# Four step orders of a six-layer attention stage, laid out anew

**Profiler page.** How to read it: one execution, slowest core, us unless ns; L and a number is a source line. 1 busy time by engine, 2 the same in 40 slices (tenths; PEclk the granted TensorE clock), 3 DMA queues, 4 the chain that set the end, 5 groups by cost and what they waited for, 6 DMA issues and landing times.

```text
span 841.1 us, 24322 instructions; the slowest of 8 cores (836.1 to 841.1 us)
## 1 busy us (share of the span) xinstructions
PE 662.5 (79%) x9994; PEld 445.8 (53%) x10002; DVE 504.7 (60%) x1067; ACT 406.5 (48%) x726; POOL 416.3 (49%) x767
## 2 busy tenths in 40 slices
PE   3988588878887888888878878787866855888885
PEld 1766335555555555555546555555543732556663
DVE  2455456665766675857564858585634545567652
ACT  1455035555555464545554646464534512455652
POOL 2000175756665666666665757575603405466540
PEclk9999779999999999999998999999987966799998
DMA  7200321111132112411241115111103002000000
GB/s 141 75 2 2 104 61 42 34 47 34 41 127 79 33 42 89 117 33 41 81 125 32 41 31 168 32 43 34 40 3 100 1 0 82 2 1 1 2 2 13
DMA packets 29998, 41.53 MB, mean 49 GB/s; under 512 B 5656, under 2 KB 19008, under 8 KB 29120
## 3 DMA queue, kind: packets, MB, share of 16 engines
q1 hardware_dynamic: 29888, 39.98, 17.1%
HBM read 22.13 MB, written 0.26 MB: 27 GB/s over the span
## 4 chain that ended last, share of the span: by engine, by line
PE 49%; POOL 17%; DVE 13%; ACT 10%; issue 9%; SPq 1%; DMA 1%; POOLq 0%; ACTq 0%; DVEq 0%
PE proj L1128 11%; PE acc L1128 8%; PE sc L1128 8%; POOL rcs L576 6%; PE turn L1251 5%; PE ops L1128 5%; PE turn L1128 4%; POOL rcs L563 3%; PE turn L1350 2%; ACT region L668 2%; DVE ssq L929 2%; PE turn L1178 2%; PE turn L1299 2%; ACT oT L617 1%; DVE rcs L936 1%
## 5 line engine op out<-in xcount | busy, mean ns | idle before, releaser
L563 POOL TENSOR_TENSOR rcs<-rcs 128x512 f32<-128x512 f32 x112 | 142.2, 1272 | 144.1 <-DVE rcs L936 143.8
L1128 PE MATMUL proj<-wqkv,hT 128*128 128x512 f32 x336 | 183.9, 645 | 17.2 <-DVE rcs L936 6.0
L576 POOL TENSOR_TENSOR rcs<-rcs,inv 128x512 f32<-128x512 f32 x112 | 114.7, 1044 | 2.6
L668 ACT ACTIVATE region<-proj 128x512 f32<-128x512 f32 x112 | 66.8, 597 | 88.3 <-PE proj L1128 88.3
L929 DVE TENSOR_REDUCE ssq<-region 128x8 f32<-128x512 f32 x112 | 76.1, 680 | 35.7 <-ACT region L668 27.7
L1128 PEld LDWEIGHTS proj<-wqkv,hT 128*128 128x128 f32 x336 | 54.1, 197 | 59.7 <-issue 34.2
L1251 PE MATMUL turn<-ident,rcs 128*128 128x128 f32 x448 | 69.0, 285 | 16.2 <-POOL rcs L576 10.9
L935 DVE TENSOR_TENSOR rcs<-proj,rots 128x512 f32<-128x512 f32 x112 | 76.2, 680 | 0.0
L936 DVE TENSOR_TENSOR rcs<-proj,rots 128x512 f32<-128x512 f32 x112 | 76.2, 680 | 0.0
L1251 PEld LDWEIGHTS turn<-ident,rcs 128*128 128x128 f32 x448 | 51.6, 145 | 42.3 <-POOL rcs L576 29.0
L1128 PE MATMUL acc<-oT,wo 128*128 128x128 f32 x448 | 59.3, 287 | 17.8 <-ACT oT L617 17.4
(11 more groups left out here) (201 smaller groups left out, 1326.3 us busy)
## 6 DMA issues: line engine op xcount, KB each, us to landing
v_win<-v_tile SPq DMA_DIRECT2D x96, 130.0 KB, 2.4
wqkv<-in_L0f_wqkv SPq DMA_DIRECT2D x6, 1536.0 KB, 8.9
v_win<-v_tile SPq DMA_DIRECT2D x72, 65.0 KB, 2.1
wo<-in_L0f_wo SPq DMA_DIRECT2D x6, 512.0 KB, 10.2
w<-in_L0f_w SPq DMA_DIRECT2D x6, 341.0 KB
wqkv<-in_L1f_wqkv SPq DMA_DIRECT2D x2, 768.0 KB, 6.5
rows<-in_lb_rows SPq DMA_DIRECT2D x6, 128.0 KB, 3.4
w<-in_L0f_w SPq DMA_DIRECT2D x6, 128.0 KB
```

The costliest lines, as they stand in the source:

```text
L563: pool.tensor_tensor(rc[k % 4], rc[k % 4], rs[k % 4], ALU.add).then_inc(c.summed, 1)
L576: pool.tensor_tensor(v, v, f, ALU.mult).then_inc(c.roped, 1)
L668: act.activation(sq[k % 2], proj[(u * c.J + j) % 2][:], ACT.Square).then_inc(c.sq_ready, 1)
L1128: return pe.matmul(o, l, r, start=start, stop=stop, skip_group_check=True)
```

**Timings so far.**

- profiled execution: 842.88 us; span of the slowest core 841.1 us
- PE busy: 662.5 us (79%)
- PE weight loads busy: 445.8 us (53%)
- VectorE busy: 504.7 us (60%)
- ScalarE busy: 406.5 us (48%)
- GpSimd busy: 416.3 us (49%)
- granted TensorE clock, mean: 0.942
- chain that ended last: PE 49%, GpSimd 17%, VectorE 13%, ScalarE 10%, issue 9%
- 300 to 350 us: PE 42.87, VectorE 33.48, ScalarE 27.74, GpSimd 34.03 us busy, clock 1.00
- 550 to 600 us: PE 42.12, VectorE 36.18, ScalarE 27.39, GpSimd 31.25 us busy, clock 1.00

**Reference program.**

```python
x = L0_attn_x                                            # a core sees (2, 256, 128)
x = x + _L0_attn_ref(_layernorm(x), ...)                 # latent attention
x = x + _L0_ffn_ref(_layernorm(x), ...)                  # six layers; the changed stage ("lb")
x = x + _L1_attn_ref(_layernorm(x), ...)                 # state-space layer
x = x + _L1_ffn_ref(_layernorm(x), ...)                  # two layers ("ld")

def attn_layer(x, Wqkv, qs, ksc, Wo):                    # 16 heads of 64, window 32
    q, k, v = split(x @ Wqkv)
    q, k = l2norm(q) * qs, l2norm(k) * ksc
    q = q * cos * scale + rotate_half(q) * sin * scale   # k likewise, with 1 / scale
    out = local_attention(q, k, v)                       # softmax over 2 windows
    return out @ Wo
def ffn_layer(x, g, bln, W1, b1, W2, b2):
    xn = layernorm(x) * g + bln
    a, gate = split(xn @ W1 + b1)
    return a * gelu(gate) @ W2 + b2
for i in range(6):
    x = attn_layer(shift_tokens(x), ...) + x
    x = ffn_layer(shift_tokens(x), ...) + x
```

**Patch.** Only the four lists of the six-layer stage differ, and through the ages of the words the block for which a step is done in a given repeat. Every step is done once per block as before, by the same instructions, with the same buffers and semaphores.

```diff
@@ ORDER["lb"]
         "pe": """
-            Q1.5'' P0.0'' Q0.0' V0.0'' P0.1'' R1.0'' Q0.1' R1.1'' V0.1'' R1.2'' Q0.2' O0.0'' R1.3'' S1.0''
-            O0.1'' W0.0'' P1.0'' P1.1'' V1.0'' V1.1'' Q0.3' O1.0'' O1.1'' W1.0'' N0.0'' Q0.4' Q0.5' Q1.0'
-            B0.0'' Q1.1' F0.0'' F0.1'' R0.0' R0.1' F0.2'' D0.0'' Q1.2' R0.2' R0.3' D0.1'' D0.2'' Q1.3' S0.0'
-            Q1.4'""",
+            D0.1'' P0.0' D0.2'' P0.1' V0.0' Q0.0 R1.0' Q0.1 R1.1' V0.1' R1.2' R1.3' Q0.2 O0.0' S1.0' Q0.3
+            O0.1' Q0.4 W0.0' P1.0' P1.1' V1.0' Q0.5 V1.1' O1.0' Q1.0 O1.1' R0.0 W1.0' Q1.1 N0.0' R0.1 Q1.2
+            R0.2 R0.3 Q1.3 B0.0' S0.0 F0.0' F0.1' F0.2' D0.0' Q1.4 Q1.5""",
         "act": """
-            q1.2'' r0.2'' r0.3'' q1.3'' e0.0'' h0.0' v1.0'' p0.0'' e0.1'' v1.1'' q0.0' p0.1'' r1.0'' q0.1'
-            r1.1'' r1.2'' r1.3'' q0.2' o0.0'' o0.1'' e1.0'' e1.1'' p1.0'' p1.1'' q0.3' o1.0'' o1.1'' x0.0''
-            v0.0' v0.1' n0.0'' g0.0'' q1.0' g0.1'' q1.1' r0.0' r0.1' g0.2''""",
+            g0.1'' g0.2'' e0.0' e0.1' v1.0' p0.0' h0.0 p0.1' v1.1' q0.0 r1.0' q0.1 r1.1' r1.2' r1.3' q0.2
+            o0.0' o0.1' q0.3 e1.0' e1.1' p1.0' p1.1' v0.0 v0.1 o1.0' q1.0 o1.1' x0.0' q1.1 r0.0 r0.1 q1.2 r0.2
+            r0.3 q1.3 n0.0' g0.0'""",
         "dve": """
-            x0.0'' l0.0'' k0.0'' e0.0'' e0.1'' r1.0' e0.2'' r1.1' r1.2' r1.3' m0.0' y0.0'' h0.0 m0.1' n0.0'
-            n0.1' r0.0 n0.2' n0.3' r0.1 m1.0' m1.1' r0.2 n1.0' n1.1' n1.2' n1.3' r0.3""",
+            y0.0'' h0.0 n0.0' n0.1' r0.0 n0.2' n0.3' r0.1 r0.2 m1.0' m1.1' r0.3 n1.0' n1.1' n1.2' n1.3' r1.0
+            x0.0' l0.0' r1.1 k0.0' r1.2 r1.3 e0.0' m0.0 m0.1 e0.1' e0.2'""",
         "pool": """
-            s0.0''' m0.0'' m0.1'' a0.3'' m0.2'' m0.3'' a1.0'' a1.1'' a1.2'' i1.0'' m1.0'' m1.1'' m1.2'' a1.3''
-            m1.3'' a0.0' a0.1' a0.2' t0.0' i0.0'""",
+            m0.1' a0.3' t0.0' m0.2' m0.3' s0.0'' a1.0' a1.1' a1.2' i1.0' a1.3' m1.0' m1.1' m1.2' m1.3' a0.0
+            a0.1 a0.2 i0.0 m0.0""",
```

**Predicted.** TensorE was taken to bound the six-layer stage. Of 4.0 us of waits a repeat, 1.8 us were to be won, times 12 = 21.6, rounded to 21.5 us off 849.5: 828 us, range 810 to 849 us.

**Outcome.** The kernel now needs 6.9% less time.

The kernel after took 791.5 us (median of 5 runs, the kernel before 849.5 us beside it). The ratio is 0.9315, 95% interval 0.9277 to 0.9354: 6.9% faster, about 58 us. One of the five runs, in which one die ran at a lower clock, is left out of the ratio.

The account below looks back on a forecast made before the run.

Parts of the forecast that it names:

- TensorE bounds the stage; the work is the same: Six-layer stage: TensorE is busy about 42 of each 50 us, no other engine over 36; the new order wins only its idle time.
- Four waits hold 4.0 us a repeat: TensorE idle before output projection 7.3, values 5.6, stored-key scores 4.7, feed-forward turn 5.3 us: 22.9 us in 5.7 repeats.
- Only 45% of it comes back: 45 per cent of the 4.0 us given back, as some waits move to the next late engine: 1.8 us a repeat.
- Q0.3 and Q0.4 earlier: In TensorE's order, tile 1's scores get these two projection steps ahead of P1.0; no size given.
- the multiplications freed from the layer-norm power: In GpSimd's order, the POOL multiplications no longer stand behind the layer-norm power; no size given.
- Filling and draining cost the same: Both orders keep one projection repeat ahead of attention, so the stage's filling and draining cost about the same.
- The strongest way to slower: Block output's store and shift just ahead of next Q0.0, three F steps together: 3 us a repeat, 864 us; slower 0.14.

**Why the prediction was wrong.**

The prediction said faster, 828 us, within 810 to 849 us. The kernel took 791.5 us. The direction and the main mechanism were right; the size was less than half of the measured one, and the range too high.

**The main cause.** TensorE bounds the six-layer stage, and the new orders took its waits away: over ten repeats its time outside busy work fell from 72.4 to 30.4 us and its busy time from 358.4 to 349.2 us, 51.2 us together, of 55.3 us between the spans. What did it is work of the other block between TensorE steps of which the second waits for the first's result: with four such pairs put back directly behind each other in TensorE's list, and the other three engines' lists as after, the kernel took 838.8 us, and 47 of the 58 us were gone. That is necessary and not enough. With four fillers moved in TensorE's list of the kernel before and the other lists as before, the kernel took 850.4 us, ratio 1.003 (0.9999 to 1.0062): 22.2 us of the 29.3 us of new waits in ten repeats came where the fillers had been taken from, ahead of other TensorE steps that wait for a result, and about 7 us because one turn now came before GpSimd's product for it. The kernel after has five steps between its two layer-norm turns, a projection between its two output turns, and GpSimd's four multiplications in one run, and has none of these three waits. Which of these moves is worth how much no run shows.

**TensorE bounds the stage; the work is the same.** The first half is right: its busy share of the ten repeats rose from 83% to 92%. The second is not quite. The same 6,700 matmuls were busy 0.9 us a repeat less; in the repeats at full clock they were busy 34.8 to 36.1 us before and 34.2 to 34.4 us after. The mean time of one matmul hardly differs: 281 ns in the output projection before, from 200 to 440 us and with its waits, and 280 ns after. What differs is how the steps overlap at their edges. After, the projection behind W1.0 starts at 337.24 us, 0.17 us before W1.0 ends (335.36 + 2.05 us); before, the step behind W1.0 starts at 323.88 us, 1.06 us after W1.0's end (320.77 + 2.05 us), so nothing overlaps. The waits views of the ten repeats have 108 waits before and 51 after; 57 x 0.17 = 9.7 us is an estimate from these rows, near the 9.2 us measured. The ends of matmuls are modelled by the profiler, so this split between busy and idle is less certain than the sum of the two. The prediction had no term for it. The Trainium skill, "TensorE: Matmul & The Clock Gate", section "Step-by-step: what each phase is for", describes it: the drain of one matmul overlaps the fill of the next, and an isolated one pays for both. The trace agrees as far as the 0.17 us of overlap go, which a wait takes away.

**Four waits hold 4.0 us a repeat.** Right in size: in the ten repeats the four groups (ahead of the output projection 15.0, the values 11.0, the scores 7.8 and the feed-forward turn 10.5 us) had 44.3 us, 4.4 us a repeat. The repeat of 41.8 us was one of the shortest, the mean is 43.1 us, which changes little here. But they were not all of the idle time: the other 28 us, among them the turn of the probabilities (6.6), the projections behind the copy of v (4.9) and the turns behind the GELU product (4.8), were not in the sum. The first two of these went to zero, and of the third 3.0 us came up again at a feed-forward step.

**Only 45% of it comes back.** This is the step that failed. I took 1.8 us a repeat, on the reasoning that some waits would only move to the next late engine. The four groups fell from 44.3 to 9.1 us, 3.5 us a repeat or 80%. Two terms that the sum had at nothing came on top, 0.7 us a repeat from the rest of the idle time and 0.9 us from the busy time, which makes 5.1 us. With nothing given back, 4.0 us a repeat would still have given only 801.5 us. The reasoning behind the 45% fits a change of TensorE's list alone: there the fillers took 32.3 us of waits away, and new waits for the layer norm's result (15.2 us), for GpSimd (7.1 us more) and for the normalised values (7.0 us) ate nearly all of it. This change also laid out anew what stands around those waits. The prediction named two such moves (Q0.3 and Q0.4 earlier, the multiplications freed from the layer-norm power) and gave them no price. The second can have been worth little by itself: TensorE waited 2.0 us in ten repeats before for the products in question.

**The GpSimd chain.** The profile before had 17% of its chain on GpSimd, the one after 6%. It read like a limit of its own, and one pass less of the inverse root tested that. In the kernel before the pass gave nothing in the ten repeats (434.8 against 430.8 us); with the fillers in place it gave 10.1 us there (436.5 to 426.4 us), and the wait for GpSimd's products went from 9.1 to 1.3 us. So GpSimd was a second limit, close behind TensorE's own waits, and not the first: it held TensorE only once the turn that needs its last product had been moved forward. In the kernel after, the same pass gave 3.8 us in the ten repeats, and 11 us in all (780.1 us), where I had expected under 5 us; the rest came outside them.

**Filling and draining cost the same.** Nearly: 5.0 us of the gain had come when the first block's output was stored, of which 0.6 us was there when the stage began (its first step at 98.28 us before, 97.68 us after), and the last block cost 0.9 us more.

**The strongest way to slower** was the short path from the output of one block to the next projection, and the three feed-forward steps side by side, together 3 us a repeat. No projection of the kernel after waits for hT, and the feed-forward steps wait 3.0 us in ten repeats, 0.3 us each. The two steps left between the last output matmul and the projection covered the store and the shift.

**What stays open.** Fillers and shorter root together gave 830.2 us, and the whole change 791.5 us. Which of the other moves (the steps between the two layer-norm turns, the projection between the two output turns, GpSimd's rotary sum ahead of the multiplications and its layer-norm power behind them, the earlier fourth q/k projection) gives how much of the difference was not taken apart; nor was how much of it lies in TensorE's own list and how much in the other three. By the lists, in the kernel after the layer-norm power could not simply be put back ahead of the multiplications: TensorE turns the younger block's q first (R0.0) and the older one's layer norm (N0.0) after it, and the two would wait for each other.

**What to carry to other kernels.**

Read the waits of the engine that bounds a stage by how often they come and how long the longest is: ten waits of 0.8 us in ten repeats mean a step placed directly behind the one that it needs, and independent work of 0.5 to 1 us between the two removes nearly all of it, and some of the engine's busy time as well. Before you move a filler, ask what it covers where it stands: taken from between two other steps that depend on each other, it only moves the wait. And when a step comes earlier, ask whether its feeder has the data by then; here an unrelated step in GpSimd's list stood ahead of the product. A share of the chain is no price: a shorter step on a second limit was worth nothing in the stage until the first limit was gone.

**What the runs showed that I had not expected.**

The largest wait left is one for no semaphore, in the middle of the scores step: 13.5 us in ten repeats after, 6.9 us before. The longest, in TensorE's timeline of the kernel after (start us, us, engine, line, operation, out<-in, count, idle before):

```profile
228.40 1.44 PE L1127 MATMUL sc<-kT,region 64*32 64x64 f32 x126
233.47 0.27 PE L1127 MATMUL sc<-kT,region 64*32 64x64 f32 x2 [3.62 <-issue]
233.67 4.52 PE L1127 MATMUL turn<-xnT,w 128*128 128x256 f32 x12
```

The stages view around it:

```profile
225.50:229.50 4.00, 3.53 (x135) 2.54 (x137) 4.00 (x9) 2.97 (x6) 3.32 (x4) 1.00 0.96 343
229.50:233.50 4.00, 0.38 (x35) 0.21 (x23) 1.56 (x3) 1.05 (x1) 3.25 (x10) 1.00 0.48 153
233.50:237.50 4.00, 4.00 (x13) 2.91 (x13) 2.05 (x4) 0.95 (x2) 3.50 (x8) 0.65 0.00 0
```

126 of the step's 128 matmuls run, and then TensorE stands for 3.62 us ahead of the last two, while the DMA engines move the next layer's weights at 343 GB/s and less. Then the granted clock falls to 0.65 over 4 us, with 2 us at 0.50, the level of 1.2 GHz, and the twelve feed-forward matmuls behind it take 4.52 us. The whole repeat took 42.35 us where its neighbours at full clock took 36.17 and 36.25 us. Such gaps are in both kernels. The DMA view shows what they go with. From 231.0 to 232.1 us, within the gap, the queue for instructions moves one packet of 16 KB among the last packets of weights:

```profile
q1 hardware_dynamic: 292, 0.12, 40.4%
q8 instruction: 1, 0.02, 5.5%
```

It ends at 232.06 us, and TensorE goes on at 233.47 us, 1.4 us later. The same holds for all six of these gaps in the ten repeats of the kernel after: a 16 KB packet of this queue ends 1.2 to 1.4 us ahead of the matmul that ends the gap. In the kernel before it is 1.4 to 1.7 us. So TensorE most likely stands because its next instructions have not arrived; that the weights' traffic delays them is not shown, as no run moved it. These gaps are the largest cost left in this stage, and the granted clock fell behind the longest.
